# Row maxima placed by ScalarE, low half of every second score step in two half arrays

**Trace summary.** How to read it: one execution, slowest core, us unless ns; L and a number is a source line. 1 busy time by engine, 2 the same in 40 slices (tenths; PEclk the granted TensorE clock), 3 DMA queues, 4 the chain that set the end, 5 groups by cost and what they waited for, 6 DMA issues and landing times.

```text
span 1770.1 us, 28602 instructions
## 1 busy us (share of the span) xinstructions
PE 1663.2 (94%) x10104; PEld 740.8 (42%) x10104; DVE 1115.0 (63%) x1612; ACT 729.6 (41%) x951; POOL 1338.9 (76%) x698
## 2 busy tenths in 40 slices
PE   4899988998899999999999999999999999999987
PEld 2798875665233333333333333333333333333335
DVE  6993555556566667566655666666567566666661
ACT  4000113334355545454445445444455454454432
POOL 5885223111599999899988998998899899899990
PEclk8999997999699999999999999999999999999999
DMA  2111100000000010010001000100100010010001
GB/s 77 36 24 28 39 21 27 19 27 3 4 4 4 7 28 4 4 28 4 4 5 29 7 4 4 28 4 4 30 4 6 4 28 4 4 28 4 4 1 48
DMA packets 37501, 28.22 MB, mean 16 GB/s; under 512 B 17392, under 2 KB 31984, under 8 KB 37360
## 3 DMA queue, kind: packets, MB, share of 16 engines
q1 hardware_dynamic: 36928, 26.17, 5.9%
q10 hardware_dynamic: 432, 0.21, 0.1%
HBM read 17.85 MB, written 4.33 MB: 13 GB/s over the span
## 4 chain that ended last, share of the span: by engine, by line
PE 74%; DVE 15%; issue 7%; POOL 2%; ACT 1%; DMA 0%; DVEq 0%; SPq 0%; POOLq 0%; ACTq 0%
PE ps L1265 21%; PE ps L1227 11%; PE ps L1231 10%; PE ps L1245 8%; DVE cmax L894 5%; PE ps L1165 3%; PE ps L1119 2%; PE ps L1063 2%; DVE qlm L907 2%; DVE osum L935 2%; PE ps L1281 2%; PE ps L1295 2%; PE ps L1172 1%; PE ps L1273 1%; PE ps L1174 1%
## 5 line engine op out<-in xcount | busy, mean ns | idle before, releaser
L481 POOL TENSOR_TENSOR acc<-acc,pr 128x1024 f32<-128x1024 f32 x384 | 911.4, 2373 | 105.9 <-ACT pr L603 77.5
L894 DVE TENSOR_REDUCE cmax<-ps 128x1 f32<-128x1024 f32 x512 | 626.0, 1223 | 450.8 <-PE ps L1245 448.8
L603 ACT ACTIVATE pr<-ps 128x1024 f32<-128x1024 f32 x512 | 496.8, 1021 | 569.2 <-PE ps L1231 569.2
L1265 PE MATMUL ps<-pr,vt 128*64 128x512 f32 x2048 | 497.0, 605 | 12.5 <-DVE osum L915 12.5
L1227 PE MATMUL ps<-qhh,khl 128*128 128x512 f16 x1024 | 394.2, 385 | 5.7 <-issue 5.2
L1231 PE MATMUL ps<-qlm,kh 65*128 65x512 f16 x1024 | 392.4, 383 | 0.0
L1265 PEld LDWEIGHTS ps<-pr,vt 128*64 128x64 f32 x2048 | 129.7, 136 | 213.0 <-issue 176.4
L1245 PE MATMUL ps<-khh,qhh 64*128 64x512 f16 x1024 | 201.5, 390 | 18.0 <-DVE cmax L894 17.3
L1245 PEld LDWEIGHTS ps<-khh,qhh 64*128 64x128 f16 x1024 | 49.6, 93 | 309.8 <-DVE cmax L894 174.9
L1227 PEld LDWEIGHTS ps<-qhh,khl 128*128 128x128 f16 x1024 | 100.4, 98 | 159.7 <-issue 66.8
L481 POOL TENSOR_TENSOR acc<-pr 128x1024 f32<-128x1024 f32 x64 | 150.2, 2346 | 8.0 <-ACT pr L603 8.0
(11 more groups left out here) (166 smaller groups left out, 1720.3 us busy)
## 6 DMA issues: line engine op xcount, KB each, us to landing
share<-inverses SPq DMA_DIRECT2D x16, 512.0 KB, 6.4
qhh<-qhh SPq DMA_DIRECT2D x64, 64.0 KB, 1.9
scratch<-ukk SPq DMA_DIRECT2D x32, 96.0 KB, 1.9
sub<-scratch SPq DMA_DIRECT2D x64, 48.0 KB, 1.9
ew<-in_ew SPq DMA_DIRECT2D x24, 128.0 KB, 2.2
x<-in_x SPq DMA_DIRECT2D x4, 256.0 KB, 5.4
out<-x SPq DMA_DIRECT2D x4, 256.0 KB, 2.3
wq<-in_wq SPq DMA_DIRECT2D x1, 512.0 KB, 5.0
```

The source lines that it names most:

```text
L481: nc.gpsimd.tensor_tensor(acc[:, c % 2, :, :], first, pr[:, j, :, :], ALU.add).then_inc(pool_acc, 1)
L603: nc.scalar.activation(pr[:, j, :, :], ps[:, 2 * (j % 2):2 * (j % 2) + 2, :], ACT.Exp).then_inc(p_ready, 1)
L894: V.tensor_reduce(cmax[:, c % 2, i // 2, i % 2:i % 2 + 1], ps[:, at:at + 2, :].rearrange("p b c -> p (b c)"), AX.X, ALU.max).then_inc(mx_f ...
L1265: last = mm(ps[DK * a:DK * (a + 1), OB, :], vt[:, t, :], pr[:, t // 2, a, :], start=(t < 2), stop=(t >= KT - 2))
```

**Old kernel.**

| What | Value |
|---|---|
| Time, median of three runs | 1769.21 us |
| The profiled execution's own time | 1772.03 us |
| Its span | 1770.1 us |
| Busy share: TensorE, VectorE, ScalarE, GpSimd | 94%, 63%, 41%, 76% |
| Stretch from 1000 to 1700 us: exps of two tiles by ScalarE, 8 a head | 285, so 35.6 heads, 19.65 us a head |
| TensorE busy in the stretches 1000:1100, 1200:1300, 1600:1700 | 97.75, 96.35, 97.67 us of 100 |
| GpSimd busy in the same | 89.52, 85.32, 91.53 us |
| Granted TensorE clock in the same | 1.00, 0.98, 1.00 of full speed |
| A head that makes queries: TensorE starts it, starts `weigh_values` group 0 | 1202.28, 1210.21 us |
| The same head: VectorE's reduce before the two low queries; the low queries | 1205.42, 1.23 long; from 1206.57, 1.51 long |
| DMA copy `qhh<-qhh`, median from issue to landing | 1.9 us |
| The same head: ScalarE's two query copies | from 1205.34, 1.38 long |

**Computes.**

```python
q = (x @ Wq + bq).reshape(B, S, H, DK)
k = x @ Wk + bk
v = x @ Wv + bv
scores = jnp.einsum('bshd,btd->bhst', q, k) / np.sqrt(DK).astype(x.dtype)
w = jax.nn.softmax(scores, axis=-1)
out = jnp.einsum('bhst,btd->bshd', w, v).reshape(B, S, H * DV)
return out @ Wo + bo
```

**Modification.** SyncE now sends the 512 row maxima to a DRAM row in the order of the queries, and from there to the row of `qlm` and, broadcast, to all 128 partitions (`minus_max`). In odd steps ScalarE writes 64 times that value into banks 2 and 3 ahead of the matmuls, which then add to it. The matmuls of the low query in odd steps have 64 rows: the first tile's in the upper half of the array, the second tile's in the lower half, for which the low query and the high keys are copied by DMA to partitions 64 to 127. The four transposes and the small copy are gone. In `max_pair` the query columns are taken with a stride of four. The passes for the maxima run two pairs earlier than they did, and the making of queries stands between the high and the low part of step 1.

```diff
+            def double_low(turn, c):
+
+
+                sp.wait_ge(ql_ready, turn * HEADS + c + 1)
+                sp.dma_start(qlow[DK:2 * DK, c % RING, :], qlm[0:DK, c % RING, :]).then_inc(low_doubled[c % 2], 16)
             def head(turn, c):
                 if c % 2 == 0 and follow(turn, c) > 1:
                     double_query(turn, c + 2)
                     double_query(turn, c + 3)
+                    double_low(turn, c + 2)
+                    double_low(turn, c + 3)
+                if follow(turn, c):
+                    place_max(turn, c + 1)
                 if c >= GROUP and c % GROUP == 0:
                     share_reciprocals(turn * 2 + c // GROUP - 1)
...
+            def place_max(turn, c):
+
+
+                sp.wait_ge(rowmax_ready, turn * HEADS + c + 1)
+                sp.dma_start(maxima.rearrange("o (p t) -> (o p) t", t=TPB), m16[:, :]).then_inc(max_out, 16)
+                sp.wait_ge(max_out, turn * (16 * HEADS) + 16 * (c + 1))
+                sp.dma_start(qlm[DK:DK + 1, c % RING, :], maxima).then_inc(max_in[c % 2], 16)
+                sp.dma_start(minus_max[:, c % 2, :], maxima[0, :].partition_broadcast(P)).then_inc(minus_in[c % 2], 16)
...
+            for b in range(NB):
+                cols = slice(BT * b, BT * (b + 1))
+                sp.wait_ge(kh_ready, b + 1)
+                sp.dma_start(khigh[DK:2 * DK, cols], khl[0:DK, cols]).then_inc(khigh_in, 16)
+            place_max(0, 0)
...
-            def place_max(turn, c):
-
-                act.wait_ge(tr_ready, turn * HEADS + c + 1)
-                nc.scalar.activation(qlm[DK:DK + 1, c % RING, :], small16[DK:DK + 1, 0:BT],
-                                     ACT.Copy).then_inc(t2_ready, 1)
...
+            def place_max(turn, c, j):
+
+
+                if j == 1:
+                    act.wait_ge(minus_in[c % 2], turn * (8 * HEADS) + 16 * (c // 2 + 1))
+                if j > 1 or c > 0:
+                    act.wait_ge(p_ready, turn * (HEADS * STEPS) + c * STEPS + j - 1)
+                nc.scalar.activation(ps[:, 2:4, :], minus_max[:, c % 2, :].unsqueeze(1).broadcast_to([P, 2, BT]),
+                                     ACT.Copy, scale=MSPLIT).then_inc(placed, 1)
...
                 exp_step(turn, c, 0)
                 exp_step(turn, c, 1)
+                place_max(turn, c, 3)
                 if c % 2 == 0 and after > 1:
                     save_query(turn, c + 2)
                     save_query(turn, c + 3)
...
                     save_output(turn, c - 1)
...
                 exp_step(turn, c, 2)
                 exp_step(turn, c, 3)
+                place_max(turn, c, 5)
                 exp_step(turn, c, 4)
                 exp_step(turn, c, 5)
+                place_max(turn, c, 7)
                 if c >= GROUP and c % GROUP == 6:
                     save_outT(group)
                 exp_step(turn, c, 6)
                 exp_step(turn, c, 7)
                 if after:
-                    place_max(turn, c + 1)
+                    place_max(turn, c + 1, 1)
...
                 if after:
-                    pair_max(turn, c + 1, 2)
+                    pair_max(turn, c + 1, 4)
                 if c % 2 == 0 and after > 1:
                     low_query(turn, c + 2)
                     low_query(turn, c + 3)
                 if after:
-                    pair_max(turn, c + 1, 3)
+                    pair_max(turn, c + 1, 5)
                 if c > 0:
                     add_output(turn, c - 1)
                 if after:
-                    pair_max(turn, c + 1, 4)
-                    pair_max(turn, c + 1, 5)
+                    pair_max(turn, c + 1, 6)
+                    pair_max(turn, c + 1, 7)
+                    row_max(turn, c + 1)
                 if c > 0:
                     add_denominators(turn, c - 1)
-                if after:
-                    pair_max(turn, c + 1, 6)
+                if after > 1:
+                    pair_max(turn, c + 2, 0)
                 if c >= GROUP and 2 <= i < 2 + PAIRS:
                     normalise_pair(earlier_group, parity, i - 2)
                 if c >= GROUP and i == GROUP - 1:
                     add_group(earlier_group, parity, turn + (c // GROUP - 1) // 2)
-                if after:
-                    pair_max(turn, c + 1, 7)
-                    row_max(turn, c + 1)
+                if after > 1:
+                    pair_max(turn, c + 2, 1)
                 if c >= GROUP and i == 0:
                     invert(earlier_group)
                 if after > 1:
-                    pair_max(turn, c + 2, 0)
-                    pair_max(turn, c + 2, 1)
+                    pair_max(turn, c + 2, 2)
+                    pair_max(turn, c + 2, 3)
...
+            def key_tiles(j):
+                return [slice((2 * j + a) * P, (2 * j + a + 1) * P) for a in range(2)]
+
             def scores(turn, c, j):
 
-                keys = [slice((2 * j + a) * P, (2 * j + a + 1) * P) for a in range(2)]
+
                 slot = c % RING
-                if c == 0 and j % 2 == 0:
+                if c == 0:
                     pe.wait_ge(kl_ready, j // 2 + 1)
                     pe.wait_ge(klm_ones, j // 2 + 2)
+                if j >= 2 or c > 0:
+                    pe.wait_ge(p_ready, turn * (HEADS * STEPS) + c * STEPS + j - 1)
+                for a, keys in enumerate(key_tiles(j)):
+                    mm(bank(a), khl[:, keys], qhh[:, slot, :], start=True, stop=False)
+                    if j == 0 and a == 0:
+                        pe.wait_ge(ql_ready, turn * HEADS + c + 1)
+                        pe.wait_ge(max_in[c % 2], turn * (8 * HEADS) + 16 * (c // 2 + 1))
+                    last = mm(bank(a), kh1[:, keys], qlm[:, slot, :], start=False, stop=True)
+                last.then_inc(st_ready, 1)
+
+            def scores_high(turn, c, j):
+
+
                 if c == 0 and j == 1:
                     pe.wait_ge(kl_ready, NB)
-                if j >= 2 or c > 0:
-                    pe.wait_ge(p_ready, turn * (HEADS * STEPS) + c * STEPS + j - 1)
-                for a in range(2):
-                    dst = bank(2 * (j % 2) + a)
-                    mm(dst, khl[:, keys[a]], qhh[:, slot, :], start=True, stop=False)
-                    if j == 0 and a == 0:
-                        pe.wait_ge(ql_ready, turn * HEADS + c + 1)
-                        pe.wait_ge(t2_ready, turn * HEADS + c + 1)
-                    last = mm(dst, kh1[:, keys[a]], qlm[:, slot, :], start=False, stop=True)
-                last.then_inc(st_ready, 1)
+                pe.wait_ge(placed, turn * (HEADS * QUADS) + c * QUADS + j // 2 + 1)
+                for a, keys in enumerate(key_tiles(j)):
+                    mm(bank(2 + a), khl[:, keys], qhh[:, c % RING, :], start=False, stop=False, skip_group_check=True)
+
+            def scores_low(turn, c, j):
+
+
+                slot = c % RING
+                if j == 1:
+                    pe.wait_ge(low_doubled[c % 2], turn * (8 * HEADS) + 16 * (c // 2 + 1))
+                if c == 0:
+                    pe.wait_ge(khigh_in, 16 * NB)
+                keys = key_tiles(j)
+                mm(bank(2), kh1[0:DK, keys[0]], qlm[0:DK, slot, :], start=False, stop=True, skip_group_check=True)
+                mm(bank(3), khigh[DK:2 * DK, keys[1]], qlow[DK:2 * DK, slot, :], start=False, stop=True,
+                   skip_group_check=True).then_inc(st_ready, 1)
 
             def max_pair(turn, c, i, at=None):
 
...
                 if at is None:
                     at = MX
                     pe.wait_ge(mx_free, turn * (HEADS * MPAIRS) + c * MPAIRS + i)
-                rows = slice((i // 2) * P, (i // 2 + 1) * P)
                 for a in range(2):
                     half = slice(DK * a, DK * (a + 1))
                     m = 2 * (i % 2) + a
-                    last = mm(bank(at + a), qhh[half, c % RING, rows], khh[half, m * BT:(m + 1) * BT], start=True,
+                    last = mm(bank(at + a), qhh[half, c % RING, :].rearrange("d (p t) -> d t p", t=TPB)[:, i // 2, :], khh[half, m * BT:(m + 1) * BT], start=True,
                               stop=True)
                 last.then_inc(mx_ready, 1)
-
-            def turn_max(turn, c):
-
-                pe.wait_ge(rowmax_ready, turn * HEADS + c + 1)
-                for t in range(TPB):
-                    last = nc.tensor.transpose(small16[DK:DK + 1, t * P:(t + 1) * P], m16[:, t:t + 1], ident16[:, :])
-                last.then_inc(tr_ready, 1)
 
             def weigh_values(turn, c, g):
 
...
                 makes = c % 2 == 0 and after > 1
 
                 scores(turn, c, 0)
-                scores(turn, c, 1)
+                scores_high(turn, c, 1)
                 if makes:
+                    if c > 1:
+                        pe.wait_ge(den_added, turn * HEADS + c - 1)
+                    if c >= GROUP and c % GROUP == 0:
+                        pe.wait_ge(wo_added, turn * 2 + c // GROUP - 1 + FREE["wo_added"])
```

(93 more changed lines are left out.)

**Forecast.** TensorE was taken to bound the attention, about 97% busy. Work saved less added idle time left 0.46 us a head, 29 us; denser reduces and a longer start took perhaps 9 back: 1749 us, range 1718 to 1790.

**Outcome.** The kernel now needs 2.2% more time.

The changed kernel takes 1810.67 us (median of 4 runs, 1806.16 to 1812.5) against 1769.22 us: a ratio of 1.0223, 95% interval 1.0202 to 1.0244. The prediction was 1749 us, faster, so both the sign and the range missed.

The account below looks back on a forecast made before the run.

Parts of the forecast that it names:

- TensorE bounds the attention and GpSimd leaves room: Attention: TensorE busy about 97% of a head's 19.65 us; GpSimd needs 17.9, so up to 1.8 us can be won.
- TensorE saves 1.19 us of work a head: TensorE in attention: 0.88 us a head from overlapping low pairs plus 0.31 from dropped transposes, 76 us over 64 heads.
- the late copies: ScalarE's query copies, behind a later exp and a 1.0 us write: 1.5 us more TensorE idle every second head.
- the sum that turns this into a time: Whole kernel: net gain 0.46 us a head, 29 us in all, perhaps 9 us given back: 1749 us.
- denser reduces and a longer start, 9 us: VectorE's reduces, whose next pair follows 0.22 us sooner, and a longer start take perhaps 9 us back.
- slow strided weight loads: Stride-of-four loads, eight pairs a head: at 0.1 us more each, 51 us, kernel 1800 us; slower overall given 0.28.
- The trip of the maxima through DRAM: Maxima sent through DRAM: two copies of about 2 us, claimed to end in time.

**Why the prediction was wrong.**

The main cause of the measured slowdown: in every second head, those that make queries, ScalarE does a new 1.03 us write of the maxima ahead of its two query copies, on a path that already ended last. TensorE stood idle 1.44 us more in each of 29 such heads (1.45 + 0.41 us against 0.42), and its granted clock was 0.50 behind 17 of these stalls. With that one write moved behind the copies the kernel took 1752.3 us instead of 1810.7, 1.0% under the kernel before (ratio 0.9896, 0.9871 to 0.9921).

The attention as the traces give it, from 470 us to the start of its last groups of values (us; idle is the length less the busy time; the clock is the mean granted to TensorE):

| Kernel | Length | TensorE busy | Idle | Clock |
|---|---|---|---|---|
| Before | 1241 | 1213.5 | 27.5 | 1.00 |
| Changed | 1277 | 1180.3 | 96.7 | 0.97 |
| Changed, the write behind the copies | 1217 | 1157.3 | 59.8 | 1.00 |
| Before, with 2 us of ScalarE copies added ahead of the query copies | 1314 | 1244.3 | 69.7 | 0.97 |

The second and the third row have the same matmuls, and so have the first and the fourth. The difference in busy time between the two is what the clock cost: 23 and 31 us.

- That TensorE bounds the attention and GpSimd leaves room: right. GpSimd was 85 to 89% busy in the stretches looked at.
- That TensorE saves 1.19 us of work a head: nearly right. A low pair (the two half-height matmuls of the low query) and the pair for the maxima after it take 0.54 us together, as forecast; a quarter of a head without extras went from 4.37 to 4.16 us, and the transposes are gone. That is about 74 us over 64 heads, where 76 were forecast.
- That the late copies cost 1.5 us more idle time in every second head: right, 1.44 us was measured. The step named the cause and sized the wait.
- **The step that failed** is the sum that turns this into a time, in two places. It had no term for the clock: idle time was taken at its own length and no more. In the changed kernel the granted clock was 0.50 behind 17 of the 29 stalls of 1.45 + 0.41 us, and TensorE was busy 23 us longer for the same matmuls (1180.3 us against 1157.3 with the write behind the copies). The kernel before, with only the ScalarE copies of the last row added, has 29 stalls of 1.32 to 1.54 us ahead of the pair and a mean clock of 0.97 too: it took 80 us more, of which 42 are idle time and 31 the clock.
- The second place is the term "denser reduces and a longer start, 9 us", which was too small. The idle time beside the late copies grew by 27 us: 69 in all, less the 42 of the 29 stalls. Of the 27, 11 are in waits for a reduce that stands right behind VectorE's multiplication of an output by the reciprocals: 26 such waits in both kernels, 10 us before and 20 us now, when 10 of them are 1.1 to 1.2 us long. 8 us are waits for ScalarE's writes of the maxima, 4 are short waits of 0.19 us for the output sum in 24 further heads, and the first group of values started 2 us later.
- The named way to the slow side, slow strided weight loads, was not it. With them in place and one ScalarE write moved, the kernel took 1752.3 us. The load grew from 92 to 109 ns and a pair alone from 0.32 to 0.33 or 0.35 us: 4 such pairs a head make at most 8 us, an estimate. There is no time for a kernel that reads these columns in one piece, so their cost was not measured by itself.
- The trip of the maxima through DRAM took 6.6 us, not 4, and still cost little: at most the 7.8 us of TensorE's waits for ScalarE's writes, spread over 18 of them.

The sum for the attention: 56 us less busy time at the full clock (1213.5 to 1157.3), 23 us for the clock, 69 us more idle time. That makes 36 us more, as its length says; the whole profiled executions are 37 us apart, the medians 41. The 56 us are fewer than the 74 of work saved because a row draws part of a stall as busy: a score matmul is drawn 0.39 us long while the next one starts 0.22 us after it. With 80 further stalls that is an estimated 14 us, which leaves 4 us of the 74 open. Even with both orders put back (the write behind the copies, the queries behind the low pair) the kernel took 1749.7 us, about the forecast, and that agreement is luck: the forecast had 47 us of late copies in it, which that kernel does not have.

A low clock behind a stall could have been read from the kernel before, though not for a stall as short as 1.45 + 0.41 us. Its two longest stalls in the attention, 2.46 and 2.78 us without a cause that the profile shows, are both followed by score matmuls that take 0.63 us where they take 0.39 otherwise, at a granted clock of 0.50 from 1248 to 1250 us and from 930 to 932 us:

```profile
929.47 0.39 PE L1227 MATMUL ps<-qhh,khl 128*128 128x512 f16 x1 [2.78 <-issue]
...
930.70 0.63 PE L1227 MATMUL ps<-qhh,khl 128*128 128x512 f16 x1
```

The multiplication by the reciprocals in VectorE's timeline of the changed kernel (start, length):

```profile
1217.30 2.70 DVE L976 TENSOR_TENSOR osum<-share,osum 128x512 f32<-128x512 f32 x1
1219.92 1.21 DVE L935 TENSOR_REDUCE cmax<-ps 128x1 f32<-128x1024 f32 x1
```

GpSimd ran sums back to back all the while, and the one that ran when the multiplication began ended at 1219.45 us, 0.55 us before it did. So it is each time: of the 32 multiplications of either kernel, 28 before and 26 now began while a sum ran and ended 0.55 us after it. The others, with no sum running at their start or one that had 0.01 us left, took 0.68 to 0.69 us. In the changed kernel 10 of them begin only 0.2 us into a sum, which lasts 2.4 us, where the earliest before began 0.7 us in; so the median grew from 1.90 to 2.12 us and the longest from 2.24 to 2.73, and the reduce behind them, for which TensorE waits, came later. No kernel was run to test alone that the multiplication waits for the sum.

**What to carry to other kernels.**

Before adding work to an engine that has time to spare, look for the place in its order: the same 1 us write by ScalarE took 58 us more of the kernel's time ahead of two copies that others waited for than behind them. When a forecast has TensorE stand idle again and again for as long as here, 1.45 + 0.41 us, ask what its clock will do as well: in the kernel before, with nothing added but what made the copies late, 42 us more idle time came with 31 us more busy time for the same matmuls, at a mean clock of 0.97 against 1.00. And a saved instruction on the bounding engine is worth its length only if the waits that end last do not grow with it: of 74 us saved, the better orders kept 18 to 21.

**What the runs showed of the hardware.**

In the changed kernel TensorE's granted clock was 0.50 behind 17 of 29 stalls of 1.45 + 0.41 us, and the eight matmuls of values there took 2.7 to 3.6 us; behind the other 12 they took 1.94 us, and the rows do not show why. In the kernel before with the added copies it was 0.50 behind 19 of 29 stalls, most of 1.51 + 0.43 us. Behind the 10 single stalls of 1.13 to 1.16 us in the changed kernel the values took 1.94 us. The VectorE multiplication `osum<-share,osum`, begun while the GpSimd sum `acc<-acc,pr` ran, ended 0.55 us after that sum in 54 cases, and took 0.68 to 0.69 us where no sum was running at its start. The weight load of 64x128 float16 for a pair of the maxima took 109 ns in the changed kernel, with its columns 8 bytes apart, and 92 ns in the kernel before, with them in one piece. The broadcast of one 1 KB row of DRAM to 128 partitions (`minus_max<-maxima`) took 3.7 us to land, and the copy of half as many bytes from one half of the partitions to the other (`qhh<-qhh`) 1.9 us.
